# Routing and scattering each batch beside the next batch's attention, with experts in pages of 64 rows taken batch by batch

## The diff under test

- The routing of a chunk (the output projection, the first layer norm, the router's scores, the top eight, the ranks that give the rows) is cut into pieces, and each piece has a fixed place between the score tiles of the next batch's attention units. They share the attention's PSUM banks, which are handed round in a fixed order of jobs. GpSimd's scatters for a batch stand there too, up to sixteen for a unit.
- The last batch's routing, the rest of the scatters and the turning of the weights come after attention, in one block with the experts and the sums.
- Experts work on pages of 64 rows, eight pages and eight experts in a step of 512 rows. A batch has 36 such steps, and two steps of the shared expert on its chunks: 152 in all. Of the eight weight copies of a step VectorE makes six and ScalarE two. Rows lie so that a partition reads and writes four rows at once.
- The weights of the chosen experts are found in twelve picks on VectorE between the steps (four more ahead of them), each for two tiles of tokens.
- A batch's rows are gathered while the next batch's steps run; the last batch's after the last step.

```diff
--- before.py
+++ after.py
@@ sizes @@
-HALVES = 2
-HTILES = TILES // HALVES
-HCHUNKS = CHUNKS // HALVES
-ROUTED = HTILES * TOPK + EXPERTS
-LAG = 2
-U = 4
-STEPS = -(-((ROUTED + HTILES) // CT + LAG) // U) * U
-HROWSX = STEPS * CH
+PAGE = 64
+PAGES = CH // PAGE
+PAGES_B = SEQ * TOPK // PAGE + EXPERTS
+STEPS_B = PAGES_B // PAGES
+ROWS_B = PAGES_B * PAGE
@@ build @@
-                def csb(name, shape, dt=F32):
-                    return choice.enter_context(nc.sbuf_tensor(name, shape, dt, side="right"))
-                before = csb("before", [P, P], BF16)
-                ones = csb("ones", [P, P], BF16)
-                comb_all = csb("comb_all", [P, TILES, EXPERTS])
-                mask_all = csb("mask_all", [P, TILES, EXPERTS], BF16)
-                signal = Choice(sem, passed)
-                route(nc, sem, passed, cst, wT, rwT, bo_row, eb_row, before, ones, o_tok, x, xs, x1_tok, comb_all, mask_all, signal)
-                w_all = wsb("w_all", [P, EXPERTS + 1, INTER + P])
-                dispatch(nc, sem, passed, cst, sgT, sdT, before, ones, o_tok[:, :, :, :].rearrange("p u i w -> p (u i w)"),
-                         x1_tok, comb_all, mask_all, wg, wd, w_all, idx_in, idx_out, w_top, te_dram, te_row, xs, signal)
-            experts(nc, sem, cst, w_all, te_row, xs, ys, x1_tok, idx_in, idx_out, w_top)
-        combine(nc, sem, passed, x1_tok, idx_out, w_top, ys[1], out)
+        o_ring = sb("o_ring", [P, 2, KT, P])
+        moe = Moe(sem, sb, dram)
...
+            route = Route(nc, passed, moe, cst, wT, rwT, bo_row, eb_row, o_ring, x)
+            attend(nc, sem, passed, loads, qk_stored, cst, v_all, q6, k6, o_ring, route)
+        finish(nc, sem, passed, cst, sgT, sdT, o_ring, moe, route, wg, wd, out)
@@ class Route: the work of one chunk (512 tokens), one piece at a time @@
+    def take_root(self, pool, c):
+        m = self.m
+        pool.wait_ge(m.mv_ready, c + 1)
+        pool.tensor_scalar(m.var[:, :], m.mv[:, :, 1], EPS, None, ALU.add).then_inc(m.var1_ready, 1)
+        pool.wait_ge(m.var1_ready, c + 1)
+        pool.tensor_tensor(m.rstd[:, :], m.var[:, :], m.power[:, :], ALU.pow).then_inc(m.rstd1_ready, 1)
+    def scatter(self, pool, n):
+        m = self.m
+        c, t, k = n // (CT * TOPK), n // TOPK, n % TOPK
+        if n % (CT * TOPK) == 0:
+            pool.wait_ge(m.idx_ready, c + 1)
+            if c % CPB == 0:
+                pool.wait_ge(m.cleared[c // CPB], 16 * GROUPS)
+        pool.indirect_dma_start(m.xs[c // CPB], bass.IndirectOffsetOnAxis(ap=m.idx[:, t, k:k + 1], axis=0),
+                                m.x1_ring[:, c % (2 * CPB), t % CT, :], None).then_inc(m.scattered[c], 16)
+    def score(self, pe, c, h):
+        s, m = self.s, self.m
+        s.wait_freed(pe, ("x", c))
+        s.wait_free(pe, ("r", c, h))
+        for i in range(2):
+            a = 2 * h + i
+            to = s.bank(("r", c, h))[:, i * EXPERTS:(i + 1) * EXPERTS]
+            self.nc.tensor.matmul(to, self.cst[0:1, C_ONE:C_ONE + P], self.eb_row[0:1, :], start=True, stop=False)
+            done = self.nc.tensor.matmul(to, m.x1T[:, a * P:(a + 1) * P], self.rwT[:, :], start=False, stop=True)
+        done.then_inc(s.filled, 1)
+    def rank(self, pe, c, h):
+        s, m = self.s, self.m
+        pe.wait_ge(m.base_ready, 3 * (c // CPB) + 3)
+        s.wait_free(pe, ("k", c, h))
+        for a in range(2):
+            i = c % CPB * CT + 2 * h + a
+            to = s.bank(("k", c, h))[:, a * EXPERTS:(a + 1) * EXPERTS]
+            self.nc.tensor.matmul(to, m.chosen[:, :], m.mask[:, i, :], start=True, stop=False)
+            self.nc.tensor.matmul(to, m.before[:, :], m.mask[:, i, :], start=False, stop=False)
+            for e in range(i):
+                self.nc.tensor.matmul(to, m.ones[:, :], m.mask[:, e, :], start=False, stop=False)
+            done = self.nc.tensor.matmul(to, self.cst[0:1, C_ONE:C_ONE + P], m.base[0:1, :], start=False, stop=True)
+        done.then_inc(s.filled, 1)
...
+    def add_residual(self, dve, c):
+        t, m = self.t, self.m
+        t.wait_filled(dve, ("y", c))
+        dve.wait_ge(m.xb_ready, c + 1)
+        if c:
+            dve.wait_ge(m.x1_ready, c)
+        self.nc.vector.tensor_tensor(m.r, t.bank(("y", c)).rearrange("p (a e) -> p a e", e=P), m.x_res[c % CPB], ALU.add
+                                     ).then_inc(t.freed, 1)
+    def make_x1(self, dve, c, h):
+        m = self.m
+        if h == 0:
+            dve.wait_ge(m.rstd1_ready, c + 1)
+            if c >= 2 * CPB:
+                dve.wait_ge(m.scattered[c - 2 * CPB], SCATTERED)
+                dve.wait_ge(m.x1_stored[c - 2 * CPB], 16)
+        for a in (2 * h, 2 * h + 1):
+            done = self.nc.vector.tensor_scalar(m.x1_ring[:, c % (2 * CPB), a, :], m.r[:, a, :], m.mv[:, a, 0:1], m.rstd[:, a:a + 1],
+                                                ALU.subtract, ALU.mult)
+        if h == 1:
+            done.then_inc(m.x1_ready, 1)
+    def mark_top(self, dve, c, a):
+        m = self.m
+        if a == 0:
+            dve.wait_ge(m.top_found, 2 * c + 2)
+            if c:
+                dve.wait_ge(m.mask_ready, c)
+            apart(dve, self.passed)
+        done = self.nc.vector.match_replace(m.rep[:, a, :], m.top8[:, a, :], m.key[c % 2][:, a * EXPERTS:(a + 1) * EXPERTS], 1.0)
+        if a == CT - 1:
+            done.then_inc(m.replaced, 1)
...
@@ attend: where each piece stands in a unit of attention @@
+        K_TURN_O, K_PROJECT, K_STATS, K_X1, K_TURN_X1, K_SCORE, K_KEY, K_TOP, K_MARK, K_MASK = 4, 7, 9, (14, 15), 17, (20, 22), 24, (25, 26), (28, 29, 30, 31), 33
+        K_ROOT = 12
+        K_COUNT, K_PLACE, K_NAME = 2, 5, 22
+        K_RANK, K_SORT, K_ROWS = {2: (9, 12), 3: (3, 6)}, {2: (12, 15), 3: (6, 9)}, {2: 17, 3: 11}
+        K_SCATTER = (0, 1, 4, 12, 13, 16, 17, 24, 26, 27, 29, 30, 32, 33, 35, 36)
...
+        def chunk_beside(b, g):
+            return CPB * (b - 1) + g % 2 if b else None
...
+            def unit(b, g, last):
+                u = attention_unit(b, g)
+                for k in range(NE):
+                    for m, (c, j) in enumerate(groups):
+                        if j >= CT * c and through[m] - 1 == k:
+                            mask_values(u, m)
+                    if b and g < 2 and k == K_ROOT:
+                        route.take_root(pool, chunk_beside(b, g))
+                    if (b, g, k) in scatter_at:
+                        route.scatter(pool, scatter_at[b, g, k])
@@ experts -> finish: one step @@
-            def step(half, n, s):
-                dve.reg_load(experts_of, te_row[0:1, half, bass.ds(CT * n, CT)])
-                dve.wait_ge(downed, TWO + STEPS * half + n - 1)
-                for a in range(CT):
-                    e = dve.snap(experts_of[a], min_val=0, max_val=EXPERTS)
-                    done = nc.vector.tensor_scalar(w_st[s][:, a, :], w_all[:, bass.ds(e, 1), :].rearrange("p o w -> p (o w)"),
-                                                   1.0, None, ALU.mult)
-                done.then_inc(staged, 1)
+            def stage(n):
+                b, i = steps[n][1:]
+                if i == 0:
+                    dve.wait_ge(te_loaded, 16 * BATCH)
+                dve.reg_load(experts_of, te_row[0:1, b, PAGES * i:PAGES * i + DVE_PAGES])
+                if n >= WST:
+                    dve.wait_ge(downed, n - WST + 1)
+                for q in range(DVE_PAGES):
+                    e = dve.snap(experts_of[q], min_val=0, max_val=EXPERTS)
+                    done = nc.vector.tensor_scalar(w_st[n % WST][:, q, :], w_all[:, bass.ds(e, 1), :].rearrange("p o w -> p (o w)"),
+                                                   1.0, None, ALU.mult)
+                done.then_inc(staged, 1)
...
+                act.reg_load(experts_of, te_row[0:1, b, PAGES * i + DVE_PAGES:PAGES * (i + 1)])
+                if n >= WST:
+                    act.wait_ge(downed, n - WST + 1)
+                for q in range(ACT_PAGES):
+                    e = act.snap(experts_of[q], min_val=0, max_val=EXPERTS)
+                    done = act.copy(w_st[n % WST][:, DVE_PAGES + q, :], w_all[:, bass.ds(e, 1), :].rearrange("p o w -> p (o w)"))
...
-                for a in (0, 2, 1, 3):
-                    done = nc.tensor.matmul(ps_h[two][a // 2 * INTER:(a // 2 + 1) * INTER, a % 2 * P:(a % 2 + 1) * P],
-                                            w_st[s - 1][:, a, 0:INTER], xT[two][:, a * P:(a + 1) * P], start=True, stop=True,
-                                            skip_group_check=True)
-                done.then_inc(gated, 1)
+                else:
+                    pe.wait_ge(staged, n + 1 - owns[n + 1])
+                    pe.wait_ge(staged_too, n + 1 - owns[n + 1])
+                    for h in range(2):
+                        for a in (0, 2, 1, 3):
+                            cols = slice(a % 2 * P + h * PAGE, a % 2 * P + (h + 1) * PAGE)
```

(158 more changed lines are left out.)

1528 lines of the change are left out of this document (759 added, 769 removed).

## The computation

```python
# x: (4, 1024, 128)
k = (x @ Wk.T).reshape(B, T, 16, 8); q, v likewise
k = layernorm(k, kln_g, kln_b) * E ** (-0.25); q likewise
att = softmax(where(causal, -inf, q @ k.T))
x = layernorm(x + (att @ v) @ Wo.T + bo)

probs = sigmoid(x @ router_w.T + expert_bias)            # 160 experts
top_w, top_idx = top_k(probs, 8)
top_w = top_w / (sum(top_w) + 1e-9) * 2.5
combine[token, top_idx] = top_w
h1 = silu(einsum('th,eih->eti', x, w_gate)) * combine    # 64 wide
routed = einsum('eti,ehi->th', h1, w_down)
shared = silu(x @ w_gate_shared.T) @ w_down_shared.T
x = layernorm(x + routed + shared)
```

## Baseline

| what | value |
| --- | --- |
| median of 3 runs | 1433.28 us (1433.25 to 1434.74) |
| the profiled execution: its own time | 1437.69 us |
| the profiled execution: its span | 1435.9 us |
| TensorE, matmul busy | 990.4 us (69%) |
| VectorE busy | 905.3 us (63%) |
| ScalarE busy | 729.9 us (51%) |
| GpSimd busy | 665.9 us (46%) |
| mean traffic with HBM | 150 GB/s over the span |

### One profiled run, no edit

How to read it: one execution, slowest core, us unless ns; L and a number is a source line. 1 busy time by engine, 2 the same in 40 slices (tenths; PEclk the granted TensorE clock), 3 DMA queues, 4 the chain that set the end, 5 groups by cost and what they waited for, 6 DMA issues and landing times. The chain is left out here.

```text
span 1435.9 us, 29175 instructions
## 1 busy us (share of the span) xinstructions
PE 990.4 (69%) x8308; PEld 607.1 (42%) x8308; DVE 905.3 (63%) x2595; ACT 729.9 (51%) x1495; POOL 665.9 (46%) x741
## 2 busy tenths in 40 slices
PE   6619999999999999865460613999989888810000
PEld 3313344334443343244350512888878776710000
DVE  1759787878888887047689961444437666554544
ACT  4611676667776766642130312888868676620000
POOL 5010222222222222122277777777657777357775
PEclk9955999999999999777575755999999999965555
DMA  3782243335433442212393813999999989742221
GB/s 123 238 249 60 66 135 100 101 112 163 126 101 101 131 138 79 75 45 58 68 248 82 209 54 105 297 300 299 296 265 293 260 239 253 218 115 66 64 68 48
DMA packets 291799, 217.17 MB, mean 151 GB/s; under 512 B 63012, under 2 KB 264456, under 8 KB 291720
## 3 DMA queue, kind: packets, MB, share of 16 engines
q1 hardware_dynamic: 263432, 136.48, 34.5%
q0 software_dynamic: 28288, 79.73, 18.4%
HBM read 96.33 MB, written 119.54 MB: 150 GB/s over the span
## 5 line engine op out<-in xcount | busy, mean ns | idle before, releaser
L659 DVE TENSOR_REDUCE top<-ps_top 128x1 f32<-128x512 f32 (+1 forms) x512 | 302.2, 650 | 63.7 <-PE ps_top L742 39.1
L618 ACT ACTIVATE prob<-ps_s 128x512 f32<-128x512 f32 (+1 forms) x512 | 257.0, 582 | 114.8 <-PE ps_s L759 72.7
L1515 DVE TENSOR_SCALAR w_st<-w_all 128x192 f32 x640 | 140.7, 281 | 182.7 <-PE ps_d L1597 133.6
L742 PE MATMUL ps_top<-k,q 56*128 56x512 bf16 (+3 forms) x768 | 222.3, 353 | 34.4 <-DVE causal L710 28.6
L759 PE MATMUL ps_s<-q,k 56*128 56x512 bf16 (+3 forms) x768 | 195.6, 343 | 12.6 <-ACT prob L618 5.3
L1597 PE MATMUL ps_d<-w_st,hT 128*128 128x128 f32 x1280 | 189.9, 292 | 0.0
L775 PE MATMUL ps_o<-prob,v_now 128*32 128x512 f32 (+3 forms) x1536 | 177.1, 536 | 4.8 <-ACT prob L618 3.8
L1597 PEld LDWEIGHTS ps_d<-w_st,hT 128*128 128x128 f32 x1280 | 158.9, 195 | 28.4 <-issue 28.4
L589 POOL TENSOR_SCALAR_AFFINE_SELECT prob<-prob 128x512 f32<-128x512 f32 x128 | 79.7, 634 | 192.1 <-ACT prob L618 141.8
L1478 POOL DMA_INDIRECT first_rows<-expert_out,idx_out x128 | 130.0, 1016 | 53.5 <-issue 40.5
L1222 POOL DMA_INDIRECT expert_in<-x_tok,idx_in x128 | 126.5, 989 | 55.1 <-issue 41.5
(11 more groups left out here) (190 smaller groups left out, 1438.8 us busy)
## 6 DMA issues: line engine op xcount, KB each, us to landing
expert_in<-zeros POOLq DMA_DIRECT2D x16, 2560.0 KB, 13.4
xg<-expert_in SPq DMA_DIRECT2D x160, 256.0 KB
expert_out<-y SPq DMA_DIRECT2D x160, 256.0 KB
o_tok<-L_ffn_w_down SPq DMA_DIRECT2D x32, 320.0 KB
q<-q_split SPq DMA_DIRECT2D x32, 224.0 KB
k<-k_split SPq DMA_DIRECT2D x32, 224.0 KB
o_tok<-L_ffn_w_gate SPq DMA_DIRECT2D x16, 320.0 KB
expert_in<-x_tok,idx_in POOLq DMA_INDIRECT x256
```

Source lines behind the costliest of these rows:

```text
L618: act.activation(prob[:, slot + heads[0], 0:n], ps_s[(NE * u + k) % BANKS][:, 0:n], ACT.Exp).then_inc(prob_ready, 1)
L659: nc.vector.reduce_max(top[:, heads[0], cols[0]:cols[0] + 1], scored, AX.X).then_inc(top_taken, 1)
L742: done = nc.tensor.matmul(bank[:, end - w:end], q6[g][half, h // 2, i * P:(i + 1) * P], k6[g][half, h // 2, j0:j0 + w], start=True, stop=n ...
L1515: done = nc.vector.tensor_scalar(w_st[s][:, a, :], w_all[:, bass.ds(e, 1), :].rearrange("p o w -> p (o w)"), 1.0, None, ALU.mult)
```

## Timing with the edit

Slower: a run takes 11.6% more time than it did.

The change made the kernel slower. It took 1602.96 us, the median of four runs (1597.34 to 1604.98), against 1434.01 us before (1433.25 to 1441.53): 1.1156 times the time, with a 95% interval of 1.1126 to 1.1185.

A forecast was written before the change was run, and what follows sets the result against it. It took VectorE's work, near 430 us, to bound the expert steps, and GpSimd's indirect transfers the end. Stage changes summed as 1436 - 160 - 86 + 60 + 68 = 1318 us profiled, 1316 for the median, range 1260 to 1385.

The forecast's parts named there:

- What goes, between attention and the experts: Between attention and experts: three batches' routing and scattering hide beside attention, so about 105 of 267 us stay, 160 less.
- What goes, at the end: Last gathers: 64 indirect transfers instead of 128, at 1.25 us each 80, with the tail 88 us, so 86 less.
- Attention, put at 60 us more: Attention: routing beside it adds some 5 us of TensorE and 7 of VectorE work per each of twelve units, 60 us given.
- The experts, put at 445 us: Expert steps: VectorE's copies, picks, sums and overheads near 430 us, and its bursts stall TensorE; 445 us taken, 68 more.
- the bursts and the three buffers: Expert steps: VectorE's bursts stall TensorE, as only three weight buffers lie between; VectorE near 430 us, stage taken as 445.
- The page form, feared to be dear: Expert steps: 152 steps instead of 160, but a step of eight pages has twice the matmuls and copies.
- The prediction's way to slower: Routing waits in attention (+110), page steps of 3.5 us (experts 532), weights delaying the start by 50: about 1450 us; slower 0.04.

## Afterwards

### Why the prediction was wrong

The prediction was 1316 us, with a range of 1260 to 1385 and a chance of 0.95 for faster; the kernel took 1603. The main cause of the outcome is the expert steps, which went from 377 to 611 us. Two orders of work hold them up. Each step's load of rows stands behind a store that waits for a result two passes of the loop later; putting the stores two steps later took the stage to 528. And VectorE's weight copies stand behind picks (which find the weights of the chosen experts), sums (which add up the gathered rows) and waits for those rows; with that work left out as well the stage took 344. The second cause is attention, from 510 to 659 us.

Point by point, by the stages of the profile:

- **What goes, between attention and the experts: right in kind.** It was put at 105 us instead of 267, and measured 132. Scatters and routing of three batches did leave that stretch.
- **What goes, at the end: right.** 88 us were expected where 174 had been, and 93 were measured. A gather is 0.95 us busy with 0.3 before the next, as before.
- **Attention, put at 60 us more: it was 149.** The direction was right (TensorE was busy for 484 of 510 us, so work beside it isn't free), the size wasn't, for two reasons. The work was undercounted: with the routing's later pieces moved four score tiles on in each unit, the clock of attention was 0.91 as in the kernel before, and attention still took 92 us more, with TensorE busy for 77 more where 60 had been counted. And the clock was left out: in the change it averaged 0.81, and that move took 57 us off, of which TensorE's six waits at the turning of x1 (the layer norm's output) were 9.5. Six waits of 2.05 us put into the kernel before, where no routing stands around them, cost about their own length and no clock. With the waits kept and the router's score matmuls replaced by short ones, attention fell by 58 us, of which 34 were the matmuls themselves, and the clock came back in part, to 0.87. So it takes waits in the midst of the routing's small work to bring most of the lower level, and the scores lengthen it; which of that work does it, beside the scores, isn't shown, and each of these three kernels was run once. The Trainium skill, "TensorE: Matmul & The Clock Gate", section "Part 1: The HAM clock gate (the "warmup" mystery)", says that the array runs throttled unless its activity releases it. The trace agrees only in part: the clock fell from 1.00 to 0.50 behind a wait of 1.81 us, but in the ten us that followed at 0.50 TensorE counts as busy throughout.
- **The experts, put at 445 us: they took 611. This is the step that failed.** The prediction added up each engine's work, found VectorE at some 430 us and took the stage to be little more than that. The three kinds of work that it counted on VectorE (weight copies, picks and sums) made 317 us, and VectorE was busy for 317 us of the stage (the rest of the 430 was an estimate for register loads, waits and accumulator reads); no engine was busy for more than 372. So the work was sized well enough, and the step from there to the stage's time was wrong. What set the time was order. First, the load: in the kernel before, a store took the result that its own pass of the loop had made, so the load behind it was issued three steps ahead of its use. The change stores a step's result by the step's own number, two passes before it is there; SyncE waits for it, and the load behind gets little more than one step of lead (in one step of the trace it was issued 4.2 us ahead of its use), against 3.3 us from issue to landing. With the stores put two steps later and nothing else touched, TensorE's wait for the loads fell from 169 to 21 us, the stage to 528 and the kernel from 1603 to 1517. This can be read from the code, where SyncE issues the load of step n + 3 and then the store of step n, and the prediction never asked when a load is issued. Second, VectorE: with the picks and sums then left out of the steps, the stage fell to 344 us and the kernel, which lacks that work, to 1329. Of these 184 us, 136 are VectorE's busy time; the rest is about what it had stood, 46.8 us, in three waits of up to 16 us for gathered rows at the start of a batch. TensorE waited 17.75 us in the longest case, because a stage buffer of three steps doesn't bridge such a stop, and 155 us in all; without picks and sums it waited 9 us for the copies, and its clock rose from 0.77 to 0.98, which shortened the same matmuls by 53 us. The prediction named the bursts and the three buffers, but allowed only 15 us for them.
- **The page form, feared to be dear: it wasn't.** With the stores two steps later and without picks and sums the new step takes 2.26 us, against 2.36 in the kernel before (which had the first half's sums beside its steps), with eight experts in it instead of four.

The prediction's way to slower had the right parts (in-order engines waiting in attention, +110; a page step of 3.5 us) and put them at 1450 us with a chance of 0.04. Measured were +149 and 4.0 us. The sum of its misses is 89 (attention) + 27 (between) + 166 (experts) + 5 (end) = 287 us, but for rounding all of the distance from 1316 to 1603.

On the load, the Trainium skill, "DMA: Bandwidth & Descriptors", says in the section "Anatomy of one DMA — SWDGE (gpsimd) path" that the DMA engines don't wait on semaphores: any such wait happens on the issuing sequencer. The trace agrees: in a step of the kernel after, a load of rows is issued at 1033.91, 0.36 us behind the store ahead of it, though the rows in its buffer had been read before 1021. Its section "Rules for kernel authors" advises to issue a DMA early and to wait for it late; the 83 us that two steps of lead gave back in the stage are that rule's price here.

What stays open: how much the load order alone costs once VectorE's other work is gone. Picks and sums left out with the stores in their old place wasn't tried, so the split of the 267 us (611 to 344) into 83 and 184 may depend on the order in which the two are taken away.

### What to carry to other kernels

Adding up busy time bounds a pipelined stage from below only. For each transfer, ask which instruction stands before its issue in the same queue and for which step's result that waits, and compare the lead that is left with the time to landing; for each engine that feeds another, ask how long its longest single stop is (its waits included) against the steps of buffer between them. Where small work is put beside dense matmuls, price it at both levels of TensorE's clock.

### What the runs showed of the hardware

- TensorE's clock fell to half in the routing units of attention though TensorE counts as busy for nearly all of them: in the stretch from 498.5 to 508.5 us, at 0.50, for 10.00 of 10 us. It wasn't the wait alone (six of 2.05 us in the kernel before left the mean clock at 0.93), nor the fp32 score matmuls alone (they started at 500.31, when it had fallen), and with the pieces a few tiles later the mean was 0.91 instead of 0.81.
- A step of eight 64-row pages ran in 2.26 us at a clock of 0.98, no slower than the step of four 128-row tiles at 0.97. The DMA share was 0.87 there at 285 GB/s, against 0.94 at 268 GB/s before, with four rows (2 KB) side by side for each partition instead of single rows. What the layout did by itself wasn't tried.
